# Five projections of queries and keys of the second batch as split products

### What does this kernel compute?

```python
def _L0_attn_ref(x, W_in, b_in, W_out, b_out):
    proj = x @ W_in.T + b_in                  # 256 -> 3 * 1024
    q, k, v = ...                             # 16 heads of 64 each
    q, k = _rope(q, sin, cos), _rope(k, sin, cos)
    att = softmax(causal(q @ k.T / 8))
    return (att @ v) @ W_out.T + b_out
x = x + _L0_attn_ref(_layernorm(x), ...)
x = x + _L0_xattn_ref(_layernorm(x), ctx_1024, ...)
x = x + _L0_ffn_ref(_layernorm(x), ...)
```

### What does the change do?

Five of the eight projections of batch 1 (n = 3 to 7) are made from xt_hi, xt_lo and new parts of the weights, wqk_hi and wqk_lo. ScalarE makes the upper parts (three before the first step, two in steps 1 and 2), VectorE the lower parts of n = 3 and 4 in step 1, GpSimd those of n = 5, 6 and 7 in steps 1, 8 and 9. The split of xt moves: on ScalarE from step 4 to right behind the copy of xt in step 3, on VectorE from step 8 to the end of step 4.

```diff
+    SPLIT, ON_VECTOR = 3, (3, 4)
     wqk = early("wqk", [P, KT, 2048])
+    wqk_hi = early("wqk_hi", [P, KT, 256 * (8 - SPLIT)], f32r)
+    wqk_lo = early("wqk_lo", [P, KT, 256 * (8 - SPLIT)], f32r)
...
+    def qk_part(n):
+        raw, at = slice(256 * n, 256 * n + 256), slice(256 * (n - SPLIT), 256 * (n - SPLIT) + 256)
+        return wqk[:, :, raw], wqk_hi[:, :, at], wqk_lo[:, :, at]
...
 # GpSimd
+        def split_qk(n):
+            whole, hi, lo = qk_part(n)
+            pool.wait_ge(qk_hi_done, n - SPLIT + 1)
+            nc.gpsimd.tensor_tensor(lo, whole, hi.bitcast(f32), ALU.subtract).then_inc(qk_lo_pool_done, 1)
...
+            if live and first and t in (1, 8, 9):
+                split_qk({1: 5, 8: 6, 9: 7}[t])
...
 # ScalarE
-            if live and first and t == 4:
-                split_xt()
+            if live and first and t in (1, 2):
+                split_qk(5 + t)
...
                     if kind == "x":
                         copy_xt(of)
+                        split_xt()
...
+        def split_qk(n):
+            whole, hi, _ = qk_part(n)
+            act.wait_ge(wqk_loaded[n], 16)
+            nc.scalar.copy(hi, whole).then_inc(qk_hi_done, 1)
...
             move(nc.scalar, 0, 0, range(2, NJ))
+            for n in range(SPLIT, 6):
+                split_qk(n)
...
 # VectorE
-            if live and first and t == 8:
-                split_xt()
+            if live and first and t == 1:
+                for n in ON_VECTOR:
+                    split_qk(n)
...
                     if kind == "qk":
                         rotate(of, n)
+            if live and first and t == 4:
+                split_xt()
+        def split_qk(n):
+            whole, hi, lo = qk_part(n)
+            dve.wait_ge(qk_hi_done, n - SPLIT + 1)
+            nc.vector.tensor_tensor(lo, whole, hi.bitcast(f32), ALU.subtract).then_inc(qk_lo_vector_done, 1)
...
 # TensorE
             bank = projection_bank(("qk", b, n))
+            if b == 1 and n >= SPLIT:
+                pe.wait_ge(xt_lo_done, 1)
+                if n in ON_VECTOR:
+                    pe.wait_ge(qk_lo_vector_done, n - SPLIT + 1)
+                else:
+                    pe.wait_ge(qk_lo_pool_done, n - SPLIT - len(ON_VECTOR) + 1)
+                _, hi, lo = qk_part(n)
+                for half in range(2):
+                    at = slice(P * half, P * half + P)
+                    for k in range(KT):
+                        last = three(bank[:, T * half:T * half + T], (hi[:, k, at], lo[:, k, at]),
+                                     (xt_hi[:, k, :], xt_lo[:, k, :]), k == 0, k == KT - 1)
+                last.then_inc(qk_ready.sem, 1)
+                return
```

More of the change, by code:

```diff
@@ L222, in self_attention @@
     xt_hi_done, xt_lo_done = sem("xt_hi_done"), sem("xt_lo_done")
+    qk_hi_done, qk_lo_vector_done, qk_lo_pool_done = (sem(f"qk_{done}") for done in
+                                                      ("hi_done", "lo_vector_done", "lo_pool_done"))
     qk_ready = count("qk_ready", 8)
```

### Where does the old version spend its time?

One profiled execution on the slowest core, in us unless ns is written; L12 is line 12 of the kernel. 1 busy time (PEld: TensorE's weight loads), 2 busy tenths in 40 slices (PEclk: granted clock), 3 DMA queues, 4 the chain that ended last, 5 costly groups with the idle time before them and its releaser, 6 DMA issues.

```text
span 218.3 us, 4392 instructions; the slowest of 8 cores (212.8 to 218.3 us)
## 1 busy us (share of the span) xinstructions
PE 196.1 (90%) x1426; PEld 150.1 (69%) x1426; DVE 157.3 (72%) x406; ACT 133.9 (61%) x405; POOL 119.6 (55%) x210
## 2 busy tenths in 40 slices
PE   2798999999999999999999899799877999989690
PEld 1677467766776688777877787678556666868580
DVE  1169847997889437878448888646979578899972
ACT  2100335666457776879676989966989485465540
POOL 1228437775469438755554879566998745122000
PEclk9999999999999999999999999799997699999999
DMA  5874952584033297100000282000000000000003
GB/s 134 194 250 118 234 133 50 119 235 103 6 72 74 56 199 210 48 2 3 0 3 0 15 288 90 0 5 0 3 0 0 0 5 0 0 0 5 0 0 99
DMA packets 13063, 15.01 MB, mean 69 GB/s; under 512 B 2672, under 2 KB 9584, under 8 KB 13040
## 3 DMA queue, kind: packets, MB, share of 16 engines
q1 hardware_dynamic: 12848, 14.46, 25.5%
q10 hardware_dynamic: 192, 0.26, 0.5%
HBM read 10.00 MB, written 0.52 MB: 48 GB/s over the span
## 4 chain that ended last, share of the span: by engine, by line
PE 65%; DVE 19%; ACT 7%; issue 4%; POOL 2%; DMA 1%; DVEq 0%; POOLq 0%; ACTq 0%
PE out_bank L632 7%; PE pair L632 6%; PE turned L681 5%; PE score L667 4%; PE y L697 4%; PE turned L1270 4%; ACT x_prob L1042 3%; PE out_bank L601 3%; DVE x_nmax L1129 2%; PE y L1286 2%; PE out_bank L603 2%; PE out_bank L602 2%; PE pair L667 2%; PE pair L1177 2%; DVE f_piece_top L1696 2%
## 5 line engine op out<-in xcount | busy, mean ns | idle before, releaser
L945 POOL TENSOR_SCALAR x_prob<-x_prob,x_rden 128x256 f32<-128x256 f32 x64 | 32.1, 515 | 16.4 <-DVE x_rden L1134 16.4
L372 POOL TENSOR_TENSOR s_rotated<-s_straight,s_crossed 128x512 f32<-128x512 f32 x16 | 20.4, 1277 | 19.4 <-DVE s_crossed L516 19.3
L380 POOL TENSOR_SCALAR s_prob<-s_prob,s_rden 128x128 f32<-128x128 f32 x32 | 18.5, 580 | 17.6 <-DVE s_rden L551 17.5
L1270 PE MATMUL turned<-ident,x_prob 128*128 128x128 f32 x128 | 21.7, 298 | 3.7 <-POOL x_prob L945 2.1
L1042 ACT ACTIVATE x_prob<-score,x_nmax 128x256 f32<-128x256 f32 x44 | 20.8, 487 | 4.7 <-DVE x_nmax L1129 4.7
L440 ACT ACTIVATE s_prob<-score,s_nmax 128x128 f32<-128x128 f32 x21 | 7.8, 373 | 23.7 <-DVE s_nmax L545 23.7
L1270 PEld LDWEIGHTS turned<-ident,x_prob 128*128 128x128 f32 x128 | 14.4, 147 | 10.5 <-POOL x_prob L945 5.2
L545 DVE TENSOR_REDUCE s_nmax<-score 128x1 f32<-128x128 f32 (+1 forms) x42 | 12.8, 346 | 6.9 <-PE score L670 6.8
L632 PE MATMUL out_bank<-s_xt,s_wqk 128*128 128x256 f32 x64 | 17.3, 418 | 0.0
L632 PE MATMUL pair<-s_xt,s_wqk 128*128 128x256 f32 x64 | 15.8, 391 | 0.8 <-DVE s_crossed L516 0.7
L1129 DVE TENSOR_REDUCE x_nmax<-score 128x2 f32<-128x512 f32 x22 | 14.9, 679 | 1.6 <-PE pair L1254 1.6
(11 more groups left out here) (220 smaller groups left out, 625.4 us busy)
## 6 DMA issues: line engine op xcount, KB each, us to landing
s_kq<-s_rotated SPq DMA_DIRECT2D x60, 64.0 KB, 2.0
s_wqk<-a_w_qk SPq DMA_DIRECT2D x8, 256.0 KB, 6.7
f_w_in<-f_w SPq DMA_DIRECT2D x2, 1024.0 KB, 8.7
s_wv<-a_w_v SPq DMA_DIRECT2D x2, 512.0 KB, 7.5
x<-x SPq DMA_DIRECT2D x2, 256.0 KB, 5.2
x<-a_w_o SPq DMA_DIRECT2D x1, 512.0 KB, 5.7
s_stage<-a_w_o SPq DMA_DIRECT2D x1, 512.0 KB, 7.1
x_prob<-c_w_k SPq DMA_DIRECT2D x1, 512.0 KB, 3.9
```

Of the source, the lines that this page charges most:

```text
L372: nc.gpsimd.tensor_tensor(rotated[:, g % 2, :, n % 2, :], straight[:, n % 2, :, :], crossed[:, n % 2, :, :], ALU.add).then_inc(rotated_don ...
L380: nc.gpsimd.tensor_scalar(pr[:, 0:P], pr[:, 0:P], rden[:, h % 4, 0:1], 1.0, ALU.mult, ALU.mult)
L945: last = nc.gpsimd.tensor_scalar(pr, pr, rden[:, h % 4, q:q + 1], 1.0, ALU.mult, ALU.mult)
L1270: last = nc.tensor.transpose(t_bank[h % 2][:, T * k + P * q:T * k + P * q + P], prob[:, h % 4, T * q + P * k:T * q + P * k + P], ident[:, :])
```

### How long did it take before?

| | before |
|---|---|
| median of 3 runs | 218.65 us (216.93 to 219.18) |
| the profiled execution's own time | 220.13 us |
| its span | 218.3 us (slowest of 8 cores; the others 212.8 to 214.5) |
| TensorE (PE) busy | 196.1 us, 90% |
| VectorE (DVE) busy | 157.3 us, 72% |
| ScalarE (ACT) busy | 133.9 us, 61% |
| GpSimd (POOL) busy | 119.6 us, 55% |
| granted TensorE clock, slowest core | 0.975 |
| PE on the chain that ended last | 65% |

### What was predicted before the run?

The prediction took TensorE to bound the kernel where the change acts: 218.65 us less some 1.5 us from five shorter projections gives 217.1, taken as 217.3 us for possible waits for VectorE, with a range from 215.7 to 219.2.

### Did it help?

Change in run time: -0.75%.

| | before | after |
|---|---|---|
| median of 20 runs each | 218.64 us | 216.71 us |
| ratio of the runs, 95% interval | | 0.9925 (0.9902 to 0.9948), that is 1.64 us less (1.14 to 2.14) |
| spans of the eight cores in the profiled execution | 212.8 to 218.3 us | 210.8 to 214.4 us |
| PE busy | 196.1 us x1426 | 193.6 us x1446 |
| DVE, ACT, POOL busy | 157.3, 133.9, 119.6 us | 159.4, 136.6, 124.6 us |

The ratios leave out executions in a slower state (one die over 1% longer at a lower clock, or the time over 1.5% above the fastest of the same kernel); the medians are of all runs.

A forecast was written before the change was run, and what follows sets the result against it.

The forecast's parts named there:

- TensorE bounds the kernel there, and what it gives moves all that follows forward: Where the change acts, 35 to 65 us, TensorE bounds the kernel; a shorter product moves everything behind it forward.
- The forecast's sum: Over the whole kernel, 218.65 us less 1.5 us from the five projections gives 217.1 us.
- Each projection saves 0.30 to 0.31 us: In the steps at 43 us and from 52 to 65 us; the five save some 1.5 us.
- The added work is off the path: ScalarE's five copies at its beginning, VectorE's subtractions and GpSimd's three of about 1.3 us fit beside TensorE's work.
- The moved subtraction of x would put 1.38 us on VectorE, which "just fits": Moved from about 48 to about 38 us, it adds 1.38 us where VectorE is busy 7.97 of 10.30 us.
- The strongest way to slower: At 36 to 55 us, rotation and maxima held up, TensorE waits 0.5 to 1 us repeatedly; slower by over 1%: 0.1.
- the 0.2 us added for single waits of TensorE: TensorE may wait for VectorE in single steps, so 217.3 us was taken instead of the sum's 217.1.

### Why was the prediction right in its time, and which step was off?

The main cause, shown: TensorE sets the pace in self-attention, and five projections that took 1.73 or 1.92 us of f32 products take 1.44 or 1.62 us with three fp32r products for each f32 one. That is 0.29 or 0.30 us each, and 1.50 us on "the stretch", which is the distance from TensorE's first transpose of batch 0's self-attention to the first of batch 1's: 47.60 us before, 46.10 after, alike on every core. The whole kernel gained 1.64 us (1.14 to 2.14). With the same added work and the f32 products put back, the stretch was 47.59 us as before and the gain was gone; with three of the five, 0.90 us were gained; with one product fewer for each, another 2.40 us went.

**TensorE bounds the kernel there, and what it gives moves all that follows forward: held for the work, not for the clock.** The stretch shrank by the product of number and size with five projections, with three, and with two products instead of three. The work behind the stretch is no longer than it was: on cores of the kernel before whose granted clock didn't fall, and whose last output transfer wasn't slow, it took 131.0 to 131.1 us, and the quickest cores of the changed kernel took 131.1 us for it. But in the changed kernel the clock fell behind the stretch on nearly every core, and most of the profiled cores took 132.2 us or more for the rest. The median core gained only 0.9 us of the 1.5 (213.7 and 212.8 us; 16 executions each, from different sessions). The forecast's sum has no term for this. That the kernel's time still moved by about 1.5 us is in part luck: the time is that of the slowest core, and the slowest core mostly had such falls before the change too. The last section has the figures.

**Each projection saves 0.30 to 0.31 us: held, 0.29 to 0.30 measured.** The size came from the output projection's products of the same 128x256 shape, measured both behind transposes and behind values' products. Neither case could have been taken from the mean duration of a matmul in the page, since neighbours overlap (an fp32r product shows 0.28 us and advances the chain by 0.12).

A projection's four f32 products (the trace records each as two instructions) take 1.73 us, 0.43 each, and an fp32r product 0.12, a factor of 3.6; three products for one so save 0.29 of 1.73 us. The Trainium skill, "FP8 and Floating Point Precision", section TensorE Precision Notes, puts true FP32 at four passes through the array. The factor of 3.6 comes near that. If an fp32r product is one pass, three for one save a quarter, 0.43 of 1.73 us, an estimate from that page; measured is two thirds of it.

**The added work is off the path: held, in the stretch.** With all of it kept and the f32 products put back, the stretch was the old 47.59 us. For the whole kernel the ratio of that run to the kernel before was 1.0037 (0.9993 to 1.0081), which leaves a small cost open.

**The moved subtraction of x would put 1.38 us on VectorE, which "just fits": wrong in its size.** In its new place it took 0.68 us:

```profile
37.74 0.68 DVE L557 TENSOR_TENSOR s_xt_lo<-s_xt,s_xt_hi 128x512 fp32r<-128x512 f32 x1
```

At the old place it had begun at 47.33 us, while GpSimd's product of the rotation ran from 46.89 to 48.16 us, so that about half of its 1.38 us was waiting. In the kernel before:

```profile
46.89 1.27 POOL L372 TENSOR_TENSOR s_rotated<-s_straight,s_crossed 128x512 f32<-128x512 f32 x1 [0.97 <-DVE s_crossed L516]
47.33 1.38 DVE L530 TENSOR_TENSOR s_xt_lo<-s_xt,s_xt_hi 128x512 fp32r<-128x512 f32 x1
48.63 1.21 DVE L524 TENSOR_TENSOR s_wv_lo<-s_wv,s_wv_hi 128x1024 fp32r<-128x1024 f32 x1
51.21 1.33 DVE L524 TENSOR_TENSOR s_wv_lo<-s_wv,s_wv_hi 128x1024 fp32r<-128x1024 f32 x1
```

The reverse happened elsewhere: the values' two subtractions on VectorE, 1.21 and 1.33 us before, became 1.92 and 1.64 us, as GpSimd's product of the rotation and its new subtraction ran beside them. The forecast added durations for each engine alone and missed that the two engines lengthen each other. VectorE so had no idle time from 41.6 to 51.3 us, but it never came late for TensorE.

**The strongest way to slower, 220.5 us, with TensorE waiting for a bank or for scores between 36 and 55 us: didn't occur.** TensorE was busy for 27.98 of the 28 us from 34 to 62 us. Even with each projection cut to two products, and VectorE busy for 9.33 of the 10 us from 52 to 62 us, TensorE had no idle time there.

**The time, 217.3 us from 215.7 to 219.2: measured 216.71 us.** The sum alone gave 217.1; the 0.2 us added for single waits of TensorE (the forecast says "less", but its figure goes up) were not needed. The median of all runs is 216.71; by the ratio the changed kernel stands at 217.0.

### What carries over to other kernels?

Where an engine runs a long stretch without idle time and the chain of waits holds it alone, a saving is number times size, and the size is best taken as the distance between neighbours on the chain for the same shape, and from the same place behind the same neighbour. Three fp32r products in place of each f32 one give only 0.29 of the 1.73 us of a projection, so their price, the splitting, has to find free time on other engines. What TensorE gives in one stage can go back in part where the clock falls in a later one, and only a look at every core shows that. A gain below the scatter of whole executions can still be settled by the distance of two instructions of that engine, equal here on eight cores to 0.04 us.

### What did the runs show of the hardware?

**VectorE's subtraction of two SBUF tensors and GpSimd shut each other out.** In the changed kernel GpSimd had begun its product at 45.95 us, VectorE's subtraction started at 46.38, and took 1.92 us; GpSimd's next instruction then took 1.34 us and ended just behind VectorE's:

```profile
45.95 1.26 POOL L382 TENSOR_TENSOR s_rotated<-s_straight,s_crossed 128x512 f32<-128x512 f32 x1 [0.57 <-DVE s_crossed L543]
47.19 1.34 POOL L396 TENSOR_SCALAR s_prob<-s_prob,s_rden 128x128 f32<-128x128 f32 x1
48.51 0.47 POOL L398 TENSOR_SCALAR s_prob<-s_prob,s_rden 128x256 f32<-128x256 f32 x1
48.95 1.26 POOL L389 TENSOR_TENSOR s_wqk_lo<-s_wqk,s_wqk_hi 128x512 fp32r<-128x512 f32 x1
```

```profile
46.38 1.92 DVE L551 TENSOR_TENSOR s_wv_lo<-s_wv,s_wv_hi 128x1024 fp32r<-128x1024 f32 x1
48.22 0.61 DVE L572 TENSOR_REDUCE s_nmax<-score 128x1 f32<-128x128 f32 x2
```

VectorE's 1.92 us are, by an estimate from these starts, about 0.8 us of waiting until GpSimd's product ends at 47.21 and 1.1 us of work. The same GpSimd instruction took 0.37 us where VectorE ran nothing of that kind, as in the kernel before:

```profile
50.65 0.37 POOL L380 TENSOR_SCALAR s_prob<-s_prob,s_rden 128x128 f32<-128x128 f32 x1 [0.19 <-DVE s_rden L551]
```

With GpSimd's subtractions moved away, VectorE's second one fell from 1.64 to 1.33 us, while its first, still beside the product of the rotation, stayed at 1.91 us. The Trainium skill, "SBUF — State Buffer", section Who interferes with whom, states that a VectorE instruction with two SBUF inputs contends with a GpSimd instruction that reads SBUF, and calls the port pair that the two share an exclusive lock. The trace agrees, with the numbers above.

**The granted clock fell on more cores after the change.** After the change the clock of core 5 fell to half (1.2 GHz) at 137.0 us, behind 8 us with 6.46 us of TensorE work (us, then busy time and instructions of PE, PEld, DVE, ACT and POOL, granted clock, DMA share, GB/s):

```profile
129.00:137.00 8.00, 6.46 (x64) 4.86 (x62) 5.74 (x14) 7.82 (x23) 7.08 (x14) 1.00 0.27 92
137.00:140.40 3.40, 3.02 (x15) 3.06 (x16) 2.13 (x6) 3.10 (x11) 0.93 (x2) 0.51 0.01 2
```

Core 1 of the same execution did a little less TensorE work in these 8 us, 6.39, and kept its clock:

```profile
129.00:137.00 8.00, 6.39 (x63) 4.79 (x62) 6.01 (x13) 8.00 (x23) 7.00 (x14) 1.00 0.07 24
137.00:140.40 3.40, 3.26 (x30) 3.12 (x30) 1.79 (x5) 3.40 (x13) 0.93 (x2) 1.00 0.01 2
```

Such falls came in three places, at some 135 to 139, 157 and 160 to 167 us. They came on 2 of 8 cores of the kernel before, on 3 and on 7 of 8 in the two profiles with f32 products and all splits, on all 24 cores in the three profiles of kernels with the gain in full and all three products, on 3 of 8 with three of the five projections, and on 5 of 8 with two products. From batch 1's first transposes to the end, a core of the kernel before with no fall and no slow last transfer took 131.0 to 131.1 us. Of the changed kernel, a core with the first fall alone took 132.2 to 132.9 us, with the middle one alone 131.1 to 131.5, with the last alone 133.0, and with the first and the last 134.3 to 134.7.

Chance alone doesn't explain this. In the profiles a core had such a fall just where its mean granted clock was under 0.994. Over 16 executions each, those that the ratios compare, that holds for 58 of 128 cores of the kernel before and for 121 of 128 of the changed one. Side by side on one chip with those 16 of the kernel before, it holds for 63 of 64 cores of the changed kernel with GpSimd's subtractions made earlier, and for 42 of 72 with all splits and f32 products. So the falls came mainly with the shorter stream of TensorE, and not with the added work. On a typical core they take back much of the gain: the median core took 213.7 us before and 213.15 with GpSimd's subtractions made earlier (212.8 in the changed kernel's own 16), though each saved 1.5 us in the stretch. The slowest core of an execution took 215.5 us on average before, and 214.0 (214.4) after; of the 16 slowest cores before, 9 had a clock of 0.982 or less already. Why the shorter stream brings the falls isn't shown. The amount of work taken away doesn't decide it, as the kernel with two products has fewer falls than the one with three; where the stretches of less TensorE work come to lie may, but no run tests that.
